# Turned-group copies dealt out anew between ScalarE and VectorE, and router shares formed on GpSimd

**Trace summary.** The page is one execution under the profiler, slowest core; times in us unless marked ns, Lnnn a source line. Parts: engine busy times, 40 slices in busy tenths (PEclk is TensorE's granted clock), DMA queues, the critical chain, the costliest instruction groups (busy, mean ns, idle before and its releaser), DMA issues. The chain is left out here.

```text
span 934.8 us, 23773 instructions
## 1 busy us (share of the span) xinstructions
PE 719.1 (77%) x6259; PEld 494.1 (53%) x6259; DVE 691.5 (74%) x2257; ACT 473.1 (51%) x1687; POOL 614.1 (66%) x1109
## 2 busy tenths in 40 slices
PE   3888999999947989448999999999811289879770
PEld 1555566566533666325666666666510156557550
DVE  3787899999966564138999999999878756775334
ACT  2886888888841221036777777777600033433220
POOL 4888666666643577367888888888210376777772
PEclk9999999999977999679999999999955589999895
DMA  5212222222113333033444444433100226655568
GB/s 161 79 46 72 78 75 81 78 84 84 72 58 102 98 109 104 17 116 112 139 131 140 140 143 143 139 123 127 57 12 1 76 53 162 187 162 164 162 181 240
DMA packets 98730, 100.61 MB, mean 108 GB/s; under 512 B 24510, under 2 KB 76076, under 8 KB 98658
## 3 DMA queue, kind: packets, MB, share of 16 engines
q1 hardware_dynamic: 88306, 88.25, 30.2%
q0 software_dynamic: 6656, 9.66, 3.7%
q10 hardware_dynamic: 3696, 1.84, 0.7%
HBM read 60.84 MB, written 44.17 MB: 112 GB/s over the span
## 5 line engine op out<-in xcount | busy, mean ns | idle before, releaser
L574 ACT ACTIVATE P<-bank,mx 128x120 f32<-128x120 f32 x1024 | 277.5, 430 | 70.4 <-DVE mx L876 70.4
L473 PE MATMUL bank<-ident,P 128*120 128x128 f32 x1024 | 167.3, 286 | 28.7 <-ACT P L574 24.1
L473 PEld LDWEIGHTS bank<-ident,P 128*120 128x120 f32 x1024 | 106.0, 137 | 117.1 <-issue 71.3
L876 DVE TENSOR_REDUCE mx<-bank 128x4 f32<-128x480 f32 x256 | 150.3, 649 | 20.8 <-PE bank L455 17.6
L1761 POOL DMA_INDIRECT xg<-token_rows,tokens x64 | 66.9, 1045 | 69.5 <-DVE tokens L1815 50.6
L446 PE MATMUL bank<-bp,identr 128*128 128x480 f32 x256 | 87.3, 427 | 0.0
L1771 POOL DMA_INDIRECT expert_sums<-y,sum_rows x64 | 72.4, 1131 | 22.6 <-issue 18.9
L491 PE MATMUL bank<-PT,Vb 120*32 120x128 f32 x2048 | 82.5, 279 | 5.1 <-DVE PT L884 4.3
L676 POOL TENSOR_TENSOR Km<-Kf,kmask 128x480 f32<-128x480 f32 x64 | 63.2, 987 | 28.1 <-ACT Kf L558 27.4
L641 POOL TENSOR_TENSOR rstd<-rs,minus_half 128x1 f32<-128x1 f32 x128 | 72.9, 569 | 10.7
L455 PE MATMUL bank<-Km,qf 32*128 32x480 f32 x512 | 71.4, 627 | 3.0 <-POOL Km L676 2.9
(11 more groups left out here) (244 smaller groups left out, 1687.4 us busy)
## 6 DMA issues: line engine op xcount, KB each, us to landing
expert_sums<-zeros SPq DMA_DIRECT2D x32, 512.0 KB, 3.4
choice_rows<-zeros SPq DMA_DIRECT2D x32, 384.0 KB, 2.4
yrows<-choice_rows SPq DMA_DIRECT2D x32, 384.0 KB, 3.1
XT<-expert_sums SPq DMA_DIRECT2D x16, 512.0 KB, 6.4
XS<-expert_sums SPq DMA_DIRECT2D x16, 512.0 KB, 6.2
w<-in_w13T SPq DMA_DIRECT2D x8, 704.0 KB, 4.1
token_rows<-payload SPq DMA_DIRECT2D x32, 128.0 KB, 1.7
ctx<-in_ctxT SPq DMA_DIRECT2D x64, 60.0 KB, 2.0
```

The lines of the kernel that those rows point to most:

```text
L473: mm = nc.tensor.transpose(TB[r % 2][0:KV, S * j:S * j + S], t.P[:, r, j, :], t.ident[:])
L574: e = nc.scalar.activation(t.P[:, r, j, :], heads(SC[r])[:, j, :], ACT.Exp, bias=t.mx[:, G * r + j:G * r + j + 1], scale=-1.0)
L876: ve.tensor_reduce(t.mx[:, G * r:G * r + G], heads(SC[r]), AX.X, ALU.min).then_inc(ev.mins, 1)
```

**Starting point.**

- median of 3 runs: 933.39 us (930.98 to 936.5)
- profiled execution: 936.52 us, span 934.8 us, mean granted clock 0.902
- TensorE (PE) busy: 719.1 us, 77%
- VectorE (DVE) busy: 691.5 us, 74%
- ScalarE (ACT) busy: 473.1 us, 51%
- GpSimd (POOL) busy: 614.1 us, 66%
- first loop, 70 to 234 us: PE 149.28, DVE 147.69, ACT 133.38, POOL 116.06 us busy of 164
- second loop, 444 to 584 us: PE 132.91, DVE 130.95, ACT 104.89, POOL 118.87 us busy of 140

**Reference program.**

```python
# B = 32 batches, S = 128 tokens, D = 128, 120 context rows, 16 heads of 8
x = x + tanh(g_xattn[0]) * xattn0(layernorm(x), ctx)          # scores masked, softmax
x = x + tanh(g_ffn[0])   * moe0(layernorm(x))                 # 64 experts, top 6 of scores + gate_b
x = x + tanh(g_xattn[1]) * xattn1(layernorm(x), ctx, fside)   # scores + fside, key padding, softmax
x = x + tanh(g_ffn[1])   * moe1(layernorm(x))                 # 8 experts, each picks its best tokens
# in each xattn:
scores = einsum('bhqd,bhkd->bhqk', q, k) * scale + bias
attn   = softmax(scores); out = einsum('bhqk,bhkd->bhqd', attn, v) @ w_o
# in each moe, the router:
scores = softmax(x @ W_router)                                # "shares": 64 wide, later 8 wide
```

**Change tried.** ScalarE copies the turned groups two and three in both loops, VectorE one and four, and TensorE's waits follow. In the first loop VectorE copies group four of the batch before ahead of group one of this batch, and picks the chosen experts (choose0) after it has turned the attention output back. In the second loop the router's shares (an eight-wide multiply into the payload and one into scores1) are formed by GpSimd instead of VectorE, and GpSimd forms the masked keys ahead of splitting the bias.

```diff
@@ TensorE
             def turn(b, r):
                 pe.wait_ge(ev.exped, G * b + r + 1)
-                if L == 1:
-                    if r == 0:
-                        used(pe, ev.pt_act, b)
-                    elif r == 2:
-                        pe.wait_ge(ev.pt_dve, 3 * b + 1)
-                    else:
-                        used(pe, ev.pt_dve, 3 * (b - 1) + (3 if r == 1 else 5))
-                elif r < 2:
-                    used(pe, ev.pt_act, 2 * (b - 1) + r + 1)
+                if r == 0:
+                    used(pe, ev.pt_act, 2 * b)
+                elif r == 1:
+                    used(pe, ev.pt_dve, 2 * b)
+                elif r == 2:
+                    pe.wait_ge(ev.pt_dve, 2 * b + 1)
                 else:
-                    pe.wait_ge(ev.pt_dve, 2 * b + r - 1)
+                    pe.wait_ge(ev.pt_act, 2 * b + 1)
...
             def values(b, v, r):
-                if L == 1 and r == 2:
-                    pe.wait_ge(ev.pt_act, b + 1)
-                elif L == 1:
-                    pe.wait_ge(ev.pt_dve, 3 * b + min(r, 2) + 1)
-                elif r < 2:
-                    pe.wait_ge(ev.pt_dve, 2 * b + r + 1)
+                if r in (0, 3):
+                    pe.wait_ge(ev.pt_dve, 2 * b + r // 3 + 1)
                 else:
-                    pe.wait_ge(ev.pt_act, 2 * b + r - 1)
+                    pe.wait_ge(ev.pt_act, 2 * b + r)
@@ ScalarE, step
-                if L == 0 and on(i, -1) is not None:
-                    keep_turned(on(i, -1), 3)
                 if here is not None:
                     exponentials(here, 0)
                     exponentials(here, 1)
...
                     exponentials(here, 2)
                     exponentials(here, 3)
+                    keep_turned(here, 1)
                     keep_turned(here, 2)
@@ GpSimd
+            def keep_shares(p, u, v):
+                Apart.wait(pool, ev.v4, p + 1 + base(2))
+                dst = t.scores1[:, :, p:p + 1] if isinstance(p, int) else t.scores1[:, :, bass.ds(p, 1)]
+                inverse = t.exrec[:, u, :].broadcast_to([128, E1])
+                nc.gpsimd.tensor_tensor(dst.rearrange("p e o -> p (e o)"), t.ex[:, u, 0:E1], inverse,
+                                        ALU.mult).then_inc(ev.shares, 1)
+                nc.gpsimd.tensor_tensor(t.payload[:, v, D:PAY1], t.ex[:, u, 0:E1], inverse,
+                                        ALU.mult).then_inc(ev.payload, 1)
...
                     add_out_bias(on(i, 2))
-                    split_bias(on(i, 2), u)
                 if on(i, 1) is not None:
                     head_keys(on(i, 1), w)
+                if L == 1 and on(i, 2) is not None:
+                    split_bias(on(i, 2), u)
                 if on(i, 3) is not None:
                     rstd(on(i, 3), w, 0, ev.stats1, ev.p1)
+                if L == 1 and on(i, -4) is not None:
+                    keep_shares(on(i, -4), u, k)
@@ VectorE, first loop
                     fence0(s5)
+                if before is not None:
+                    keep_turned(before, 3)
                 if here is not None:
                     keep_turned(here, 0)
                 if s5 is not None:
                     mark0(chosen, s5)
                 if s1 is not None:
                     turn_values(before, s1)
-                if s5 is not None:
-                    choose0(chosen, w, s5)
-                if s1 is not None:
                     invert_sums(s1)
...
                     turn_back(before, w, s1)
-                if here is not None:
-                    keep_turned(here, 1)
+                if s5 is not None:
+                    choose0(chosen, w, s5)
@@ VectorE, second loop
-            def router1(p, u, v, c):
-                c.settle()
-                c.then(ve.tensor_scalar(t.payload[:, v, D:PAY1], t.ex[:, u, 0:E1], t.exrec[:, u, :], None, ALU.mult))
-                dst = t.scores1[:, :, p:p + 1] if isinstance(p, int) else t.scores1[:, :, bass.ds(p, 1)]
-                ve.tensor_copy(dst.rearrange("p e o -> p (e o)"), t.payload[:, v, D:PAY1]).then_inc(ev.payload, 1)
...
                     turn_back(before, w, s1)
-                if here is not None:
-                    keep_turned(here, 1)
...
                     norm1(on(i, 3), w, s0)
-                if s4 is not None:
-                    router1(on(i, -4), u, k, s4)
```

More of the change, by code:

```diff
@@ L314, in attention_block @@
     ev.payload = sem("payload")
-    ev.v0, ev.v1, ev.v4, ev.p1, ev.p2 = t.chains
+    ev.v0, ev.v1, ev.v4, ev.p1, ev.p2, ev.shares = t.chains
     base = (lambda per_batch0: 0) if L == 0 else (lambda per_batch0: B * per_batch0)
     if L == 0:
-        ev.shares = sem("shares")
         ev.v5 = sem("choice_chain")
@@ L602, in router_exp @@
                 used(act, ev.payload, b - 1)
-                if L == 0:
-                    used(act, ev.shares, b - 1)
+                used(act, ev.shares, b - 1 + base(1))
                 nc.scalar.activation(t.ex[:, u, 0:sc_w], lg_ps, ACT.Exp, bias=t.negmax[:, u, :],
@@ L930, in router_invert @@
                 dve.wait_ge(ev.rexp, p + 1)
-                if L == 0:
-                    used(dve, ev.shares, p - 1)
+                used(dve, ev.shares, p - 1 + base(1))
+                if L == 1:
+                    used(dve, ev.payload, p - 1)
                 c.note(ve.reciprocal(t.exrec[:, u, :], t.exsum[:, u, :]))
@@ L1038, in step @@
                 s1 = None if before is None else Steps(dve, ev.v1, 4, before, base(4))
-                s4 = None if on(i, -4) is None else Steps(dve, ev.v4, 2, on(i, -4), base(2))
+                routed = on(i, -4)
                 if here is not None:
@@ L1042, in step @@
                         head_min(here, r)
-                if s4 is not None:
-                    router_max(on(i, -4), u)
+                if routed is not None:
+                    router_max(routed, u)
                 if before is not None:
@@ L1072, in step @@
                     turn_back(before, w, s1)
-                if here is not None:
-                    keep_turned(here, 1)
-                if s4 is not None:
-                    router_invert(on(i, -4), u, s4)
+                if routed is not None:
+                    s4 = Steps(dve, ev.v4, 1, routed, base(2))
+                    router_invert(routed, u, s4)
+                    s4.end()
                 if s1 is not None:
@@ L1082, in step @@
                     norm1(on(i, 3), w, s0)
-                if s4 is not None:
-                    router1(on(i, -4), u, k, s4)
-                for c in (s0, s1, s4):
+                for c in (s0, s1):
                     if c is not None:
@@ L1919, in flamingo_kernel @@
         Chain.steps, Chain.made = sem("vector_chain"), 0
-        t.chains = [sem(f"{x}_chain") for x in ("stats1", "normalise", "router", "rstd1", "rstd2")]
+        t.chains = [sem(f"{x}_chain") for x in ("stats1", "normalise", "router", "rstd1", "rstd2", "shares")]
         def tile(where, name, shape, dt, partitions=128):
```

**Estimate beforehand.** The prediction took VectorE's order to set the first loop's step and GpSimd's full order the second's. It summed -4.5 us for the first loop and +1.5 us for the second to 930.4 us, range 920 to 940.

**Effect.** About level: a run takes 0.48% more time than it did.

The changed kernel takes 939.25 us (median of 31 runs, 931.6 to 942.35), against 934.47 us for the kernel before in the same session (31 runs, 925.36 to 940.21). The ratio is 1.0048, 95% interval 1.0028 to 1.0067: slower by about 4.5 us (2.6 to 6.3). The profiled execution took 943.25 us, its span is 941.5 us with a mean granted clock of 0.894. It is one of the long executions of this kernel, so it shows where time went and not how much the median moved.

The account below looks back on a forecast made before the run.

Parts of the forecast that it names:

- 4.5 us gained in the first loop: First loop: VectorE's order sets a shorter step, 4 to 5 us less over 32 batches, entered in the sum as -4.5.
- 1.5 us lost in the second: Second loop: step of 8.1 us, as long as now or 0.05 us longer, some +1.5 us over the loop.
- The way to slower that the prediction named: GpSimd's two operations cost 0.6 us a step, TensorE's later values eat the first loop's gain: 941 us; slower chance 0.22.
- 0.35 to 0.45 us of GpSimd's time per step: Second loop: the two share multiplies on GpSimd, each near the 191 ns of its one-column multiply.
- a gain of 0.15 us a step: First loop: step shorter by about 0.15 us, set by VectorE's order, with ScalarE's exponentials some 0.4 us sooner.
- VectorE's idle time before its copies: First loop: 2.9 us in 100, about 0.2 us a step, should be filled by group four's copy.
- this cost for TensorE: First loop: TensorE gets group four's values later; no size given, except as part of the way to 941 us.
- VectorE's relief of 1.1 us a step: Second loop: one group copy and two router operations leave VectorE; that time was not expected back.
- the forecast 8.1 us: Second loop's step: GpSimd's order of about 7.72 us plus 0.35 to 0.45 us for the two multiplies.
- this reorders GpSimd's work and removes none: Second loop: key masks ahead of the bias split give matmuls keys sooner, which they hardly wait for; no size given.

**Why the prediction was wrong.**

The prediction was 930.4 us, faster by 3 us: 4.5 us gained in the first loop, 1.5 us lost in the second. The kernel became slower by about 4.5 us (0.28% to 0.67%). That is inside the stated range of 920 to 940 us, but on the other side of the kernel before. The way to slower that the prediction named came near the measured time (941 us) by another mechanism: it had the second loop's step grow to 8.3 us, and the mean step stayed at 8.19 us.

**The main cause is at a place that the sum put at nothing: the end of the second loop, where the change costs 3.57 us.** There the block that holds the loop ends with a drain of GpSimd, 5.7 us long in every trace that has it. In the kernel before, GpSimd was done at 679.4 us, and its drain ended at 684.8 us, just as SyncE was through with its last store (684.7 us): the drain was hidden. The last batch's router shares (its softmax over eight experts) are now formed by GpSimd, and they wait for a chain from the transposed tokens over logits, maximum and exponentials to VectorE's reciprocal. GpSimd's last operation ends at 684.2 us, the drain comes behind it, and all engines wait until 689.6. From the last batch's first reduction to the first counting pass of the next block it takes 23.99 us instead of 20.42: +3.57 us of the +4.5. The stretch hardly varies: it took 23.92 to 23.99 us in all four traces whose loop ends as the changed kernel's does. Three runs show the cause. With the shares of only the last four batches put back on VectorE it took 20.67 us. With all shares left on GpSimd and only the drain left out it took 20.87 us. With the shares moved and nothing else changed it took 23.05 us. The last 0.9 us of the 3.57 came with the copies' new owners: with the copies dealt out anew too and the masks left behind the split it is 23.99 us, and GpSimd's last share is 0.9 us later. The prediction weighed the shares as 0.35 to 0.45 us of GpSimd's time per step, which they are (208 and 204 ns), and did not look at what follows GpSimd's last instruction, so the step that failed is its view of the shares as a cost per step alone, with nothing for the loop's end.

**First loop: a gain of 0.15 us a step was forecast, and it is not there.** ScalarE did begin its exponentials earlier (0.69 instead of 1.10 us behind the first reduction of its step), and the step that the trace shows from 152 us on before, and from 151 us on in the changed kernel, went from 7.49 to 7.36 us. But the loop runs in turns of four unequal steps. Four of them took 30.06 us before (7.17, 7.49, 7.49, 7.91) and 30.02 us in the changed kernel (7.65, 7.36, 7.36, 7.65). From first to last batch the loop fell by 1.14 us, and 0.77 us came back between its last batch and the first gather, so 0.4 us remain of 4.5. The step of the prediction that failed is that VectorE's idle time before its copies, once filled, would come off the loop. From 100 to 200 us that idle time did fall, from 2.9 to 0.5 us, but VectorE's wait for TensorE's projection rose from 0.5 to 2.7 us, and TensorE now waits 7.1 us for turned groups, where it did not wait before. The prediction named this cost for TensorE and left it out of the sum. No run changed the first loop by itself, so this account rests on the two traces. In the changed kernel, VectorE's groups and then one of TensorE from 100 to 200 us (busy, mean ns of one | idle before, releaser):

```profile
L885 DVE COPY PT<-bank 120x512 f32<-120x512 f32 x28 | 18.0, 686 | 0.5
...
L920 DVE SCALAR_TENSOR_TENSOR X<-bank,gate,X 128x128 f32 x13 | 4.6, 350 | 2.7 <-PE bank L494 2.7
...
L483 PE MATMUL bank<-PT,Vb 120*32 120x128 f32 x428 | 17.5, 279 | 7.1 <-DVE PT L885 7.1
```

And its timeline in one step of the first loop:

```profile
154.27 0.43 PE L483 MATMUL bank<-PT,Vb 120*32 120x128 f32 x8 [0.46 <-DVE PT L885]
...
156.47 0.49 PE L494 MATMUL bank<-woT,oT 128*128 128x128 f32 x2
...
157.10 0.35 DVE L920 SCALAR_TENSOR_TENSOR X<-bank,gate,X 128x128 f32 x1 [0.21 <-PE bank L494]
```

TensorE waits 0.46 us for group four, which VectorE copies later than ScalarE did, and VectorE then waits 0.21 us for the projection.

**Second loop: the total was about right by luck, the reason half wrong.** It was said that VectorE's relief of 1.1 us a step would bring nothing since GpSimd's order is full. The loop took 253.80 us before and 253.84 after, +0.04 where +1.5 was forecast. But two effects of 2 us each cancel in it:

- The relief of VectorE by the shares does bring something: with the shares alone moved the loop took 251.8 us. Then GpSimd's order holds the step, and at about the forecast 8.1 us (8.12 in the mean). What was wrong is what this was compared with: 8.05 us is one of the short steps of a turn, and the mean before was 8.19 us, so moving the shares gains 2 us in the loop instead of losing 1.5. VectorE waits 0.33 us a step for GpSimd's normaliser and TensorE 0.24 us for its key masks.
- Forming the key masks ahead of the bias split costs it again: with the change complete but the masks behind the split the loop took 251.6 us. The prediction said that this reorders GpSimd's work and removes none; it missed that the masks now lie across VectorE's division of the attention output. Both operands of the division are in SBUF, and it takes 692 ns under the masks and 275 ns where they do not overlap it. The Trainium skill, "GPSIMD Engine Reference", section "Specifications", says that GpSimd's SBUF interfaces are shared with VectorE and contend with VectorE instructions that have two SBUF inputs; this case's traces agree, with those two durations.
- Moving the copy of group two to ScalarE (0.73 us of VectorE a step) brought nothing. Before, that copy stood between the attention output and the residual and filled VectorE's wait for TensorE's projection: idle there was 0.05 us a step. In the changed kernel it is 0.64 us. A wait took the copy's place.

That GpSimd alone held the changed kernel's step is refuted: with 0.46 us of its work left out the step stayed at 8.05 us, since the masks then lay across another two-input operation of VectorE (876 instead of 354 ns). VectorE's chain held it, with GpSimd's order close behind: with the masks behind the split again, VectorE's chain is 0.4 us a step shorter, but the loop gains only 2.2 us, 0.07 us a step, and then VectorE waits for GpSimd. Only with the masks cut to one column, which takes 1 us from GpSimd and the collision from VectorE, did the step fall to 7.66 us and the loop to 241.6 us.

**What is left.** The touched stretches add up to -1.14 + 0.77 + 0.04 + 3.57 = +3.2 us, inside the measured 2.6 to 6.3. The rest of the median's difference, about 1.3 us, is not settled. The profiled execution has another 4.7 us in the experts' stages, whose instructions are the same. It goes with TensorE's granted clock, which moves from execution to execution, also of one and the same kernel. Here are 258 to 322 us, at the start of the first experts' stage (the third figure from the end is the granted clock, the mean of its two levels of 1.2 and 2.4 GHz), in the kernel before, the changed kernel, and the one with the masks behind the split, whose first loop is the changed kernel's to the letter:

```profile
258.00:322.00 64.00, 43.33 (x292) 28.19 (x285) 40.57 (x166) 15.20 (x44) 26.77 (x44) 0.76 0.24 72
```

```profile
258.00:322.00 64.00, 43.69 (x255) 30.24 (x256) 39.18 (x161) 12.06 (x32) 24.98 (x41) 0.71 0.24 69
```

```profile
258.00:322.00 64.00, 43.01 (x289) 26.91 (x290) 43.08 (x171) 13.98 (x38) 29.06 (x45) 0.81 0.28 83
```

From the first gather to the second loop's first batch they took 123.83, 126.49 and 118.54 us. In all eight traces they took 118.0 to 118.5 us where that first stretch had a clock of 0.81, 123.6 to 124.0 us at 0.76 and 126.3 to 126.5 us at 0.71. The same first loop was followed by each of the three, so this is no effect of the change that these traces could show. Over 33 executions of the changed kernel, span and mean granted clock have a correlation of -0.86. The median of that clock is 0.899 there and 0.904 in 29 executions of the kernel before in the experiments' session. So a part of the 1.3 us may be clock; whether the change has a hand in that was not tried.

**What to carry to other kernels.**

When work moves to another engine, look at the end of its block as well as at the step: put last on an engine whatever is ready first, and give the final iterations' late results to an engine that leaves the block cheaply. When an engine is relieved, ask what its removed work was hiding, since a copy that stands in the place of a wait is free. And measure a software pipeline over a whole turn of its loop, or from first to last iteration, because one step can become shorter while its neighbour grows by as much.

**What the runs showed of the hardware.**

- GpSimd's drain at the end of the second loop's block took 5.67 to 5.77 us in seven traces, whether its last work was early or late. At the end of the first loop's block the same instruction took 0.85 us. The next drain behind the long one, 8 us later, took 0.05 us. The block between the two loops issues 64 indirect DMAs of GpSimd and ends without a drain; the last of them was over 270 us in the past when the long drain began. That these are what makes it long was not tried; with the drain left out, one of 5.30 us stood at the next block's end, in place of the one of 0.05 us.
- An operation of VectorE with two SBUF inputs (a 128x128 product or sum, 275 or 354 ns) took 692 or 876 ns where it overlapped GpSimd's 128x480 multiply, and ended 0.14 us behind it. Copies from PSUM beside the same multiply stayed at 0.71 us.
